# Inverse transform of a block convolution: one pair of half-length sums gives two output samples

## The edit

For each block of 256 outputs the four inverse matmuls had 256 columns each, one for each of four spectrum tiles (h, r). Now the tables hold a symmetric form of the transform: four matmuls of 256, 129, 128 and 128 columns leave a sum at columns 129 to 255 and a second one at 0 to 126 of the block's PSUM. ScalarE copies the second to SBUF in float32 (a tile "e"); VectorE adds it to the first in place, and computes the first minus it with one more operation (-2 e + the new sum). The second half comes out reversed in time, so Y multiplies by q in up to three instructions, one of them with a negative step. A half block (the last of 896 tokens) is now transformed whole. For the spectrum tiles to be the ones that this form needs, the products use the filter tiles `Hcd` twice and a half difference once: the sum `Hx[1]` goes, and `Hx[0]` is a multiplication by 0.5. The tables shrink, some addresses move, and one KV item (the last) stands earlier in the list.

```diff
...
 def make_tables():
     n = np.arange(128, dtype=np.float64)[:, None]
     kk = np.arange(128, dtype=np.float64)[None, :]
-    t = np.arange(BLK, dtype=np.float64)[None, :]
+
+
+    t = np.concatenate((np.arange(128, 256), np.arange(127, 255))).astype(np.float64)[None, :]
+    at_inv = {(1, 1): (T_INV, 0, 256), (0, 0): (T_INV + 256, 127, 256),
+              (0, 1): (T_INV + 386, 0, 128), (1, 0): (T_INV + 514, 0, 128)}
     tab = np.zeros((128, NTAB))
     tab[:, T_ID:T_ID + 128] = np.eye(128)
     for h in (0, 1):
...
         tab[:, T_FWD + 256 * h:T_FWD + 256 * h + 128] = np.cos(al) + np.sin(al)
         tab[:, T_FWD + 256 * h + 128:T_FWD + 256 * h + 256] = np.cos(al) - np.sin(al)
         psi = np.pi * (2 * (2 * kk.T + h) + 1) * (257 + t) / 512
-        tab[:, T_INV + 512 * h:T_INV + 512 * h + 256] = np.sin(psi) / 512
-        tab[:, T_INV + 512 * h + 256:T_INV + 512 * h + 512] = np.cos(psi) / 512
+        for r in (0, 1):
+            at, c0, c1 = at_inv[h, r]
+            m = (np.sin(psi) + np.cos(psi) if r else np.sin(psi) - np.cos(psi)) / 512
+            if h == r == 1:
+                m[:, 0:127] = 0.0
+            tab[:, at:at + c1 - c0] = m[:, c0:c1]
     return tab.astype(np.float32)
 
 
...
         put(pos, *it)
         pos += width(it) / 32
         if it[0] == "V" and it[3] == len(q.vseg[it[2]]) - 1:
-            put(pos + 6, "KV", it[1], it[2])
+
+            put(pos + (6 if it[1:3] != (FT - 1, q.ns - 1) else 0), "KV", it[1], it[2])
             put(pos + 8, "PMST", it[1], it[2])
             kv_end[it[1], it[2]] = pos + 8
 
...
             def fwd(h, r):
                 return tab[:, T_FWD + 256 * h + 128 * r:T_FWD + 256 * h + 128 * (r + 1)]
 
-            def inv(h, r, n):
-                return tab[:, T_INV + 512 * h + 256 * r:T_INV + 512 * h + 256 * r + n]
+
+            inverse = (((1, 1), T_INV, 0, 256), ((0, 0), T_INV + 256, 127, 129),
+                       ((0, 1), T_INV + 386, 0, 128), ((1, 0), T_INV + 514, 0, 128))
 
             ident = tab[:, T_ID:T_ID + 128]
             nder = 14
...
                         t.wait_ge(s_pr, q.products(c, 1, jp) + 5 + 3 * len(q.levels(jp)))
                         for j in range(n):
                             at = P * (first + j)
-                            w = min(BLK, q.own - BLK * (first + j))
-                            for h in range(2):
-                                for r in range(2):
-                                    mm = t.matmul(bank(7)[:, 256 * j:256 * j + w],
-                                                  Z[h][r][:, at:at + P], inv(h, r, w),
-                                                  start=(h == 0 and r == 0),
-                                                  stop=(h == 1 and r == 1))
+                            for i, ((h, r), m, c0, w) in enumerate(inverse):
+                                mm = t.matmul(bank(7)[:, 256 * j + c0:256 * j + c0 + w],
+                                              Z[h][r][:, at:at + P], tab[:, m:m + w],
+                                              start=(i == 0), stop=(i == 3))
                         mm.then_inc(s_inv, 1)
 
                 def second(p):
...
                             a.activation(Bs[r][:, at:at + w], bank(4 + n % 3)[:, 0:w],
                                          AF.Identity).then_inc(s_cev, 1)
                             n += 1
+                    elif kind == "Y":
+                        _, c, jp = it
+                        n = q.pairs[jp][1]
+                        a.wait_ge(s_inv, q.npair * c + jp + 1)
+                        z = bank(7).rearrange("p (j t) -> p j t", j=2)[:, 0:n, 0:127]
+                        e = Eb.rearrange("p (j t) -> p j t", j=2)[:, 0:n, 0:127]
+                        a.activation(e, z, AF.Identity).then_inc(s_iev, 1)
                     elif kind == "F1":
                         f1_out(it)
                     elif kind == "GE":
...
                         plus, minus = (v.tensor_add, v.tensor_sub) if h == 0 else (v.tensor_sub, v.tensor_add)
                         plus(Xw[0][:, z:], Bs[0][:, 0:w], Bs[1][:, P:P + w]).then_inc(s_win, 1)
                         minus(Xw[1][:, z:], Bs[1][:, 0:w], Bs[0][:, P:P + w]).then_inc(s_win, 1)
-                        v.tensor_sub(Hx[0][:, :], Hcd[h][1][:, :], Hcd[h][0][:, :]
-                                     ).then_inc(s_win, 1)
-                        v.tensor_add(Hx[1][:, :], Hcd[h][1][:, :], Hcd[h][0][:, :]
+                        v.tensor_sub(Hx[1][:, :], Hcd[h][0][:, :], Hcd[h][1][:, :]
                                      ).then_inc(s_win, 1)
                         v.wait_ge(s_win, k + 2)
                         v.tensor_add(Xw[2][:, z:], Xw[0][:, z:], Xw[1][:, z:]).then_inc(s_win, 1)
+                        v.wait_ge(s_win, k + 3)
+                        v.tensor_scalar_mul(Hx[0][:, :], Hx[1][:, :], 0.5).then_inc(s_win, 1)
                     elif kind == "PR":
                         _, c, h, jp = it
                         first, nj, nt, w0 = q.pairs[jp]
...
                                 v.wait_ge(s_mm, done_at["V", 2] + 1)
                         if n:
                             v.wait_ge(s_pr, n)
-                        for k, xs, hs in ((0, Xw[2], Hcd[h][0]), (1, Xw[0], Hx[0]), (2, Xw[1], Hx[1])):
+                        for k, xs, hs in ((0, Xw[2], Hx[0]), (1, Xw[0], Hcd[h][1]),
+                                          (2, Xw[1], Hcd[h][0])):
                             xin = bass.AP(xs, w0 * P, [[q.nxw * P, P], [P, nj], [-P, nt], [1, P]])
                             hin = bass.AP(hs, 0, [[q.ntap * P, P], [0, nj], [P, nt], [1, P]])
                             v.tensor_mul(prod[k][:, 0:nj * nt * P].rearrange(
...
                         v.tensor_add(qT[0][:, :], qT[0][:, :], qT[2][:, :]).then_inc(s_qa, 1)
                     elif kind == "Y":
                         _, c, jp = it
-                        w = min(512, q.own - 512 * jp)
+                        first, n, _, _ = q.pairs[jp]
+                        k = 2 * (q.npair * c + jp)
+                        v.wait_ge(s_iev, k // 2 + 1)
+                        z = bank(7).rearrange("p (j t) -> p j t", j=2)[:, 0:n, :]
+                        e = Eb.rearrange("p (j t) -> p j t", j=2)[:, 0:n, 0:127]
+                        v.tensor_add(z[:, :, 129:256], z[:, :, 129:256], e).then_inc(s_fold, 1)
+                        v.wait_ge(s_fold, k + 1)
+                        v.scalar_tensor_tensor(z[:, :, 0:127], e, -2.0, z[:, :, 129:256],
+                                               OP.mult, OP.add).then_inc(s_fold, 1)
                         v.wait_ge(s_qa, 2 * (c + 1))
-                        v.wait_ge(s_inv, q.npair * c + jp + 1)
-                        y = qT[0][:, 512 * jp:512 * jp + w]
-                        v.tensor_mul(y, bank(7)[:, 0:w], y).then_inc(s_y, 1)
+
+                        whole = min(n, (q.own - BLK * first) // BLK)
+                        if whole:
+                            y = qT[0][:, BLK * first:BLK * (first + whole)].rearrange(
+                                "p (j t) -> p j t", j=whole)
+                            v.tensor_mul(y[:, :, 127:255], z[:, 0:whole, 128:256], y[:, :, 127:255])
+                            v.tensor_mul(y[:, :, 255:256], z[:, 0:whole, 127:128], y[:, :, 255:256])
+                        if whole < n:
+                            at = BLK * (first + whole) + 127
+                            v.tensor_mul(qT[0][:, at:at + 1], z[:, whole, 128:129],
+                                         qT[0][:, at:at + 1])
+                        v.wait_ge(s_fold, k + 2)
+                        y = bass.AP(qT[0], BLK * first + 126, [[q.own, P], [BLK, n], [-1, 127]])
+                        v.tensor_mul(y, z[:, :, 0:127], y).then_inc(s_y, 1)
                     elif kind == "CL":
                         clip(it[1])
 
...
```

More of the change, by code:

```diff
@@ L28 @@
 T_ID, T_FWD, T_INV = 0, 128, 640
-NTAB = 640 + 1024
+NTAB = T_INV + 256 + 130 + 128 + 128
 SB0 = 16512
-O_CONST = 207424
+O_CONST = 208128
 O_KVT, KVT_BYTES = 0, 6144
 O_RING = O_KVT + KVT_BYTES
-O_LN, LN_BYTES = 151360, 45568
+O_LN, LN_BYTES = 151296, 45568
 def pieces(n, top=512):
@@ L112, in __init__ @@
                      prod=768 * max(n * nt for _, n, nt, _ in self.pairs), z=1024 * self.nown,
-                     qt=6 * own)
+                     qt=6 * own, e=1024)
         self.o_b = O_CONST - sum(sizes.values())
@@ L441, in build_nc @@
         s_win, s_pr, s_qa, s_y = sem("windows"), sem("products"), sem("q_taps"), sem("y_mul")
+        s_iev, s_fold = sem("inv_ev"), sem("inv_unfold")
         s_cl, s_xb, s_ob = sem("clip"), sem("x_bo"), sem("out_sum")
@@ L450, in build_nc @@
         tab = at_one("tab_sb", O_CONST, NTAB)
-        small = at_one("small", O_CONST + 3328, NCST + 240 + 1, F32)
+        small = at_one("small", O_CONST + 2624, NCST + 240 + 1, F32)
         dtmp = at_one("dtmp", O_KVT, 224, F32)
@@ L567, in programs @@
                   for r in range(2)] for h in range(2)]
```

(1 more changed line is left out.)

## The computation

```python
xn = _layernorm(x)
q, k, v = (xn @ W.T + b for W, b in ((Wq, bq), (Wk, bk), (Wv, bv)))   # each then [channel, time]
q, k = _dwconv(q, convq_w, convq_b), _dwconv(k, convk_w, convk_b)     # three taps, causal
kv = k * v
y = irfft(rfft(kv, n=4096) * rfft(ssm_kernel, n=4096))[..., :2048]    # causal long convolution
y = (y + kv * D_skip) * q
x = x + (y.T @ Wo.T + bo) + gelu(clip(round(xn @ W1.T / 0.1), -32768, 32767) * 0.1) @ W2.T
```

## Where the time went without the edit

| what | value |
|---|---|
| time, median of 3 runs | 1823.86 us (1803.43 to 1866.71) |
| the profiled execution: its own time, span of its slowest core (2) | 1820.93 us, 1819.4 us |
| TensorE (PE) matmuls busy, core 2 | 1761.1 us, 97% |
| VectorE (DVE) busy, core 2 | 1012.4 us, 56% |
| ScalarE (ACT) busy, core 2 | 662.2 us, 36% |
| chain that ended last | PE 90%, DVE 4% |
| core 2, 300 to 600 us: busy PE, DVE, ACT | 300.00, 262.40, 168.35 us |
| core 0, 300 to 600 us: busy PE, DVE, ACT | 295.31, 247.65, 164.59 us |
| DVE 128x640 bf16 add or difference (L1126, L1128), core 0 | 484 ns |
| the same at 128x1024, core 2 | 685 ns |

### Profiler output for the unedited kernel

The page is one execution under the profiler, slowest core; times in us unless marked ns, Lnnn a source line. Parts: engine busy times, 40 slices in busy tenths (PEclk is TensorE's granted clock), DMA queues, the critical chain, the costliest instruction groups (busy, mean ns, idle before and its releaser), DMA issues.

```text
span 1819.4 us, 27292 instructions; the slowest of 8 cores (1783.1 to 1819.4 us)
## 1 busy us (share of the span) xinstructions
PE 1761.1 (97%) x9344; PEld 902.4 (50%) x9344; DVE 1012.4 (56%) x1928; ACT 662.2 (36%) x1202; POOL 117.8 (6%) x228
## 2 busy tenths in 40 slices
PE   4889999999999999999899999999999999999998
PEld 2455455555555555555455555555544444444443
DVE  7665269888897888978798888622200200201101
ACT  3454455555555655555445554333310000000000
POOL 2000000000000000000000000000110000000100
PEclk9878799999999999999999999999999999999999
DMA  9641623344534433534565764545596675765842
GB/s 244 196 156 48 112 41 61 65 74 83 92 65 83 87 66 61 66 59 82 103 111 93 113 116 75 97 83 91 96 186 127 128 133 92 150 111 104 157 82 65
DMA packets 147460, 184.33 MB, mean 101 GB/s; under 512 B 105714, under 2 KB 109938, under 8 KB 144370
## 3 DMA queue, kind: packets, MB, share of 16 engines
q0 software_dynamic: 30240, 110.02, 36.2%
q1 hardware_dynamic: 117076, 72.48, 17.1%
HBM read 256.29 MB, written 23.59 MB: 154 GB/s over the span
## 4 chain that ended last, share of the span: by engine, by line
PE 90%; DVE 4%; issue 2%; DMA 2%; ACT 1%; DVEq 0%; SPq 0%; ACTq 0%
PE ps L774 57%; PE ps L861 21%; PE ps L874 5%; PE ps L819 2%; DMA lnx<-x_slab 2%; PE ps L808 1%; PE ps L833 1%; DVE stat L1028 1%; DVE lnn L1066 1%; PE ps L792 1%; DVE c_prod L1146 0%; ACT c_xnT L954 0%; DVE c_prod L1153 0%; DVE c_t L1078 0%; DVE c_t L1081 0%
## 5 line engine op out<-in xcount | busy, mean ns | idle before, releaser
L774 PE MATMUL ps<-c_xnT,c_w 128*128 128x448 bf16 (+5 forms) x4608 | 889.2, 351 | 0.0
L774 PEld LDWEIGHTS ps<-c_xnT,c_w 128*128 128x128 bf16 x4608 | 450.9, 98 | 410.7 <-issue 27.8
L774 PE MATMUL ps<-c_xnT,w 128*128 128x448 bf16 (+5 forms) x1536 | 302.2, 352 | 5.7 <-ACT c_xnT L954 5.7
L1200 DVE TENSOR_TENSOR c_ob<-ps,c_xb 128x512 f32<-128x512 f32 x28 | 19.3, 691 | 369.0 <-PE ps L874 369.0
L1153 DVE TENSOR_TENSOR c_prod<-c_prod 128x1024 bf16<-128x1024 bf16 (+2 forms) x576 | 223.9, 463 | 0.0
L774 PEld LDWEIGHTS ps<-c_xnT,w 128*128 128x128 bf16 x1536 | 151.2, 99 | 142.8 <-issue 8.3
L861 PE MATMUL ps<-c_w,c_xnT 128*128 128x512 bf16 x784 | 170.2, 379 | 0.0
L1146 DVE TENSOR_TENSOR c_prod<-c_xw,c_hx 128x2048 bf16<-128x2048 bf16 x128 | 150.6, 1219 | 0.0
L921 ACT ACTIVATE c_u<-ps,small 128x448 f32<-128x448 f32 x128 | 81.2, 636 | 160.1 <-PE ps L774 144.9
L897 ACT ACTIVATE c_t<-ps,small 128x350 bf16<-128x350 f32 (+4 forms) x128 | 84.3, 659 | 132.4 <-PE ps L774 130.1
L974 ACT ACTIVATE c_t<-ps,small 128x512 bf16<-128x512 f32 (+1 forms) x96 | 64.2, 669 | 187.3 <-PE ps L774 187.2
(11 more groups left out here) (83 smaller groups left out, 1278.8 us busy)
## 6 DMA issues: line engine op xcount, KB each, us to landing
c_w<-w POOLq DMA_DIRECT2D x105, 512.0 KB, 6.0
lnx<-x_slab SPq DMA_DIRECT2D x23, 1024.0 KB, 7.0
pm_sp<-c_pm SPq DMA_DIRECT2D x48, 256.0 KB, 2.8
w<-w POOLq DMA_DIRECT2D x23, 512.0 KB, 5.7
c_hb<-hl POOLq DMA_DIRECT2D x16, 544.0 KB, 10.6
c_xb<-x_slab SPq DMA_DIRECT2D x28, 256.0 KB, 4.0
c_w<-wo POOLq DMA_DIRECT2D x14, 512.0 KB, 5.0
out<-c_ob SPq DMA_DIRECT2D x28, 256.0 KB, 3.0
```

The lines of the kernel that those rows point to most:

```text
L774: mm = t.matmul(bank(j % 4)[:, :n], wt[:, P * k:P * (k + 1)], xnT[:, k, c0:c0 + n], start=(k == 0), stop=(k == 15))
```

## On the chip

Change in run time: +0.75%.

| | before | after |
|---|---|---|
| time, median of 20 runs each | 1825.49 us | 1832.8 us |
| ratio after to before, 95% interval | | 1.0075 [1.0047, 1.0104] |
| cores 0 and 4 (1280 tokens), median span | 1803.8 us | 1826.6 us |
| cores 1 and 5 (1024 tokens), median span | 1788.4 us | 1787.9 us |
| cores 2, 3, 6, 7 (896 tokens), median span | 1800.9 us | 1800.5 us |

The kernel became slower, by 0.75%. The ratio leaves out the slow executions (most with a whole die at a lower granted clock), which the medians of 20 hold; the medians by core are over the repeated runs (those of before from the runs beside the first four experiments) and leave out every core whose mean granted clock was under 0.985 in a run.

A forecast was written before the change was run, and what follows sets the result against it. TensorE was taken to bound the kernel on core 2, which sets the end, with VectorE close behind. 1824 us less 6.9 us for fewer matmul columns plus 1 us of waits gave 1818 us, range 1798 to 1838.

The forecast's parts named there:

- the sum: Whole-kernel time reckoned on core 2: 1824 us, less 6.9 us for fewer matmul columns, plus 1 us of waits, gives 1818 us.
- 1 us of waits: TensorE before the next inverse: 7 to 11 us until it needs the bank, chain about 2 us longer, so 1 us added.
- TensorE bounds the kernel: On core 2, matmuls filled all of 300 to 600 us; the chain of waits is 90% TensorE, with VectorE close behind.
- the columns save 7 us on core 2 and 13 on core 0: Inverse matmuls: a full block drops from 1024 to 641 columns, 0.16 us less; 6.9 us on core 2, 13 on core 0.
- That core 2 sets the end: Core 2, with three and a half blocks in 16 channel groups, was taken to set the kernel's end.
- The price of Y on VectorE: New Y operations: about 1.85 us, 1.2 us more for a pair, plus a ScalarE copy of some 0.45 us.
- The filter's half difference gives back: On VectorE, the filter's half difference was to return perhaps 0.3 us twice in a group.
- Both fit: VectorE's added work fits on both cores: busy share 87% to 91% on core 2, 83% to 90% on core 0.
- The strongest way to slower: VectorE late on core 0: 48 inverses each wait 1.7 us, ending about 1872 us; slower by over 2% given 0.07.

The follow-up runs named there:

- the first four experiments: Changed kernel without copy and unfolding, 1796.9 us; without copy, 1804.1; without unfolding, 1798.5; with both but VectorE relieved of other work, 1804.5 (cores 0 and 4).

## Looking back

### Why the prediction was wrong

The prediction was 1818 us, a small gain; the kernel took 1832.8 us, a loss of 0.75%, inside the range of 1798 to 1838 us but on the other side of before. That it lies in the range is no merit of the sum, which had 1 us of waits where core 0 got 22 us more of them.

**The main cause of the loss.** On cores 0 and 4, which own five blocks, TensorE waits for the one PSUM bank of the inverse transform: 27.0 us in 15 waits against 5.1 us in 3 before. A turn of that bank, from the start of the inverse matmuls to the end of the last multiplication by q, grew from 4.25 to 7.30 us (median of the first pairs of a group), and TensorE wants the bank again after 5.9 us (median; 3.4 to 7.5 us by group). Two thirds of the growth is VectorE coming to Y (the multiplication by q with what goes ahead of it) later, one third Y's own length. Both halves of the change to Y are needed for it: with neither the ScalarE copy nor the unfolding (the sum, the difference and the split multiplication on VectorE) these cores took 1797 us, with the copy alone 1798.5, with the unfolding alone 1804, with both 1827 us. With both, and 3.3 us in a group of other work taken off VectorE, they took 1804.5 us; with VectorE's part merely put later in its list, 1852 us. A second bank for the inverse, the most direct test, was not tried.

**The sum on core 0.** The spans of the two traces are 1803.3 and 1824.7 us, 21.4 us apart. The columns saved about 12 us (16 groups of five blocks, 0.155 us a block, by 0.31 us for two blocks). Waits for Y came to 22 us more, a new wait for the evicted q to 3.6 us, and the other waits to about 1 us less. The mean granted clock fell from 0.997 to 0.993, by an estimate from these two figures 7 us of 1803. That makes 19 or 20 us.

**TensorE bounds the kernel, and the columns save 7 us on core 2 and 13 on core 0: right as far as the matmuls go.** Two blocks went from 0.87 to 0.56 us. But on cores 2, 3, 6 and 7 the span did not move (1800.9 and 1800.5 us). With the old multiplication in place of the new Y those cores took 1785.9 us, the copy alone added 6 us to that and the unfolding alone 7 us, and both 15 us: on them the costs nearly add up and eat the gain. There TensorE did not wait for Y at all, as the room is 10 to 17 us on core 2 and its longest first turn 10.5 us. It waited ahead of the forward transforms of kv for ScalarE's evictions of earlier results: 10.5 us on core 6, against 0.6 us before. Of the 15 us gained without the new Y the columns explain 7; another 6 us are one wait for ScalarE's eviction of the filter's spectra, 5.7 to 6.8 us on each of these cores before, at most 0.9 us after and none with the old multiplication in place of the new Y. Which part of the change took it away was not tested.

**That core 2 sets the end: a reading of one trace.** It was 16 us longer than core 0 there, at a granted clock of 0.77 to 0.88 from 50 to 250 us, ahead of its first inverse at 291 us; core 0 had 0.95 to 1.00. By the medians the two kinds of core stood level (1800.9 and 1803.8 us), so a loss on core 0 soon sets the end, and a sum for core 2 alone could not show it.

**The price of Y on VectorE: right.** Forecast 1.85 us for a pair, 1.84 measured as the sum of the operations; forecast 0.45 us for the copy, 0.39 measured. The filter's half difference gives back less than was said: on core 0 0.16 us twice in a group, not 0.3 (485 and 325 ns in place of twice 484).

**The step that failed:** "The next inverse has 7 to 11 us until it needs the bank, against a chain that is about 2 us longer, so I add 1 us of waits." The room of the first pairs on core 0 was 3.5 to 7.8 us before, 6.0 us in the median, and not 7 to 11, and it was held against the 2 us that were added and not against the whole turn. The turn had taken 4.25 us of it already, as VectorE does other products between the inverse and Y, and it grew by 3 us: 7.3 us do not fit into 5.9. The 1 us of waits became 22 us. The judgement "Both fit" went by the busy share of VectorE, 83% on core 0 and 90% forecast. It measured 81% from 300 to 600 us (243 of 300 us), less than before, as VectorE stood waiting too; the busy share could not show that it was late.

**The strongest way to slower was the right mechanism on the right core, at a third of its price.** It had every one of 48 inverses wait 1.7 us and end at 1872 us; 15 waited, for 1.8 us each, and core 0 ended at 1825 us.

**The size of the loss.** It is 0.75% where cores 0 and 4 lost 23 us of 1804 (1.3%), because before the change the end was mostly set by the last of the four cores with 896 tokens, and part of the rise was hidden under it.

### What to carry to other kernels

Where two engines pass one buffer back and forth, write down its whole turn (time until the consumer gets to it, plus its work, plus every hand-over) and hold that against the producer's room until it wants the buffer again; an addition that looks small against the room can still end the slack. The room is that of the shortest place in the list, and of the core where it is shortest. Costs that cost 2 and 7 us apart can cost 30 us together once the slack is gone, so an operation moved to another engine should be tried alone and together with the rest. Look at the core that has slack as well as the slowest, and at the granted clock of the slowest: here the change ate the margin of cores that had not set the end.

### What the hardware showed that was not expected

A wait costs more than itself. On core 0 after the change TensorE waited 4.68 us for the bank, until 547.96 us. Sixteen matmuls of 320 columns took 2.34 us ahead of that wait and 4.47 us behind it, 1.9 times as long. The windows of core 0 in after, ten us each (TensorE busy, weight loads, VectorE, ScalarE, GpSimd, then the granted clock, DMA share and GB/s):

```profile
530.00:540.00 10.00, 9.94 (x71) 6.56 (x73) 8.26 (x26) 8.45 (x20) 1.58 (x3) 1.00 0.51 93
540.00:550.00 10.00, 5.27 (x36) 3.62 (x35) 8.41 (x30) 3.17 (x8) 0.53 (x1) 0.84 0.70 118
550.00:560.00 10.00, 9.95 (x63) 6.58 (x63) 4.50 (x14) 4.16 (x11) 0.59 (x1) 0.82 0.21 35
```

The granted clock is 1.00 before the wait and 0.84 and 0.82 in the windows that hold it and what follows: part of that time at the lower of the two levels, 1.2 GHz, the rest at 2.4 GHz. TensorE shows as 9.95 of 10 us busy in the last window while part of its work there runs at half speed, so the busy share hides it. The Trainium skill, "TensorE: Matmul & The Clock Gate", section "Part 1: The HAM clock gate (the "warmup" mystery)", says that the gate sets the clock by how busy the engine has been lately, with half rate after idling; the trace agrees, with 2.34 us become 4.47 us right behind the idle stretch.
